# Gated attention: a loop over single heads becomes 32 unrolled steps of two heads on different rows of the array

**Profile.** One profiled execution on the slowest core, in us unless ns is written; L12 is line 12 of the kernel. 1 busy time (PEld: TensorE's weight loads), 2 busy tenths in 40 slices (PEclk: granted clock), 3 DMA queues, 4 the chain that ended last, 5 costly groups with the idle time before them and its releaser, 6 DMA issues. The chain is left out here.

```text
span 1126.6 us, 20312 instructions
## 1 busy us (share of the span) xinstructions
PE 993.5 (88%) x7119; PEld 802.2 (71%) x7119; DVE 729.7 (65%) x1456; ACT 484.3 (43%) x1076; POOL 387.3 (34%) x417
## 2 busy tenths in 40 slices
PE   9788989897999999999998889898989884999980
PEld 5455666664788888788885678686868632999970
DVE  3476677677455555565555588787878751888855
ACT  4222344444444554555444333343434331666630
POOL 2000600001576766676661244444444314000005
PEclk9899999998999999999999999999999986999995
DMA  4000100003333343233420100000100057655513
GB/s 167 1 2 1 29 1 1 1 0 121 99 98 109 96 118 109 82 115 105 118 85 6 42 21 24 19 23 0 42 0 19 1 189 247 240 214 212 198 38 112
DMA packets 55928, 87.35 MB, mean 78 GB/s; under 512 B 4784, under 2 KB 46000, under 8 KB 53680
## 3 DMA queue, kind: packets, MB, share of 16 engines
q1 hardware_dynamic: 54320, 82.19, 22.5%
q0 software_dynamic: 1536, 4.20, 1.1%
HBM read 75.36 MB, written 11.01 MB: 77 GB/s over the span
## 5 line engine op out<-in xcount | busy, mean ns | idle before, releaser
L1519 ACT ACTIVATE e_probs<-ps,e_neg_max 128x128 f32<-128x128 f32 (+1 forms) x128 | 52.6, 416 | 112.7 <-DVE e_neg_max L1466 112.7
L1075 DVE TENSOR_TENSOR d_s_m<-ps,d_decay 128x768 f32<-128x768 f32 x64 | 58.3, 952 | 50.6 <-PE ps L1238 50.6
L120 PE MATMUL ps<-xTl,d_wh 128*128 128x512 f32 x192 | 80.2, 418 | 0.0
L129 PE MATMUL ps<-warm 128*128 128x512 bf16 x265 | 71.4, 431 | 9.5 <-PEq L984 2.8
L120 PE MATMUL ps<-xTh,d_wh 128*128 128x512 f32 x192 | 76.4, 398 | 0.0
L120 PE MATMUL ps<-xTh,d_wl 128*128 128x512 f32 x192 | 76.4, 398 | 0.0
L120 PE MATMUL ps<-wl_gated,f_wh 128*128 128x256 f32 x240 | 70.1, 292 | 2.8 <-DVE wl_gated L1818 2.0
L779 ACT ACTIVATE g_probs<-ps,g_neg_max 128x128 f32<-128x128 f32 (+1 forms) x128 | 46.8, 417 | 55.9 <-DVE g_neg_max L735 55.6
L120 PE MATMUL ps<-wh_gated,f_wh 128*128 128x256 f32 x240 | 68.4, 285 | 0.0
L120 PE MATMUL ps<-wh_gated,f_wl 128*128 128x256 f32 x240 | 68.3, 285 | 0.0
L1158 ACT ACTIVATE d_gated_hi<-d_gated 128x512 fp32r<-128x512 f32 x32 | 20.2, 632 | 110.6 <-DVE d_gated L1081 110.6
(11 more groups left out here) (359 smaller groups left out, 3302.4 us busy)
## 6 DMA issues: line engine op xcount, KB each, us to landing
f_stage<-in_w_experts SPq DMA_DIRECT2D x15, 1536.0 KB, 6.5
d_decay<-in_decay SPq DMA_DIRECT2D x32, 384.0 KB, 3.7
d_stage<-in_w_decay SPq DMA_DIRECT2D x32, 256.0 KB, 3.1
d_stage<-in_w_decay SPq DMA_DIRECT2D x32, 128.5 KB, 3.5
d_stage_v<-in_w_decay SPq DMA_DIRECT2D x32, 128.0 KB, 2.3
d_stage<-in_w_decay SPq DMA_DIRECT2D x32, 128.0 KB, 2.3
slot_rows<-warm SPq DMA_DIRECT2D x1, 3840.0 KB, 12.8
slot_outs<-f_rows SPq DMA_DIRECT2D x15, 256.0 KB, 2.2
```

Source lines behind the costliest of these rows:

```text
L120: mm = pe.matmul(out, w(k), x(k), start=(n == 0), stop=(n == 3 * len(ks) - 1))
L129: pe.matmul(out, c.warm16[:, 0:P], c.warm16[:, 0:out.shape[1]], start=True, stop=True)
L1075: dve.tensor_tensor(s_m[:, s % 2, 2 * b:2 * b + 2, :], ps[:, 2 + 2 * b:4 + 2 * b, 0:CAUSAL], decay[:], ALU.mult).then_inc(sm_ready, 1)
L1519: act.activation(probs[:, t % 4, cols], bank[:, cols], ACT.Exp, bias=neg_max[:, t % 4, b:b + 1], accum_out=sums[:, t % 4, b:b + 1]).then_i ...
```

**Old kernel.**

| what | us |
|---|---|
| median of 3 runs (1127.27 to 1127.97) | 1127.7 |
| the profiled execution: its time, its span | 1128.49, 1126.6 |
| DVE begins to pick the first key/value tile, a second, the last | 125.80, 128.30, 141.01 |
| a tile of 256 on DVE: two products (starts), two sums of 0.6 (starts), two copies | 125.80 and 126.15, 126.59 and 127.12, 127.75 |
| first maxima on DVE; the third layer's preparation starts on all engines | 150.08; 262.3 |
| last exponential ends; last output is added | 254.96; 262.06 |
| engines busy in 150 to 200: PE, DVE, ACT | 46.35, 36.57, 24.64 of 50 |
| engines busy in 200 to 206, where the loop's two rounds meet: PE, DVE, ACT | 3.93, 3.16, 0.69 of 6 |

**Computes.**

```python
def _L0_ffn_ref(x, W_gate, W_qkv):                 # B, T = 4, 256; C = 256
    H, hd = 16, 16
    gating = jax.nn.softmax(x @ W_gate.T, axis=-1)
    idx = jnp.argmax(gating, axis=-1)
    indicator = jax.nn.one_hot(idx, H, dtype=gating.dtype)
    gating_top1 = indicator * jnp.max(gating, axis=-1, keepdims=True)
    q, k, v = jnp.split(x @ W_qkv.T, 3, axis=-1)       # k, v as (B, T, H, hd)
    k_shared = jnp.einsum('bth,bthd->btd', indicator, k)
    v_shared = jnp.einsum('bth,bthd->btd', gating_top1, v)
    att = jnp.einsum('bhqd,bkd->bhqk', q, k_shared) * (1.0 / math.sqrt(hd))
    att = jnp.where(causal[None, None, :, :], att, -jnp.inf)
    att = jax.nn.softmax(att, axis=-1)
    y = jnp.einsum('bhqk,bkd->bhqd', att, v_shared)
    return y.transpose(0, 2, 1, 3).reshape(B, T, C)

x = _layernorm(x + _L0_attn_ref(x, ...))
x = _layernorm(x + _L0_ffn_ref(x, L0_ffn_W_gate, L0_ffn_W_qkv))    # the stage of the change
x = _layernorm(x + _L1_attn_ref(x, ...))
x = _layernorm(x + _L1_ffn_ref(x, ...))
```

**Modification.** The loop and its counter arithmetic go; 32 steps are written out, each with two heads. The heads of a pair lie on different groups of 32 rows (partitions) of the queries and keys, so the eight copies of the keys become two, one for even and one for odd heads, and a matmul of the scores takes 32 rows, not 128. A step has two banks for its scores (two pairs in turn), one instruction for two heads in the maxima, four exponentials, and one bank for each head's turned probabilities; the first head's are copied by DVE, the second's by ACT. DVE picks key and value with one sum, the spreading of keys goes to ACT, the second half of the keys is turned within steps 3 and 5, and the warming matmuls ahead of the loop go. The output's copy has one bank, not two.

```diff
-    SLOTS = 2
-    ITEMS = SLOTS * H0
-    QUADS = ITEMS // 4
-    PAD = 32
+    ROWS = PAD = 32
+    SPREAD = P + HD0
+    PER = H0 // 2
+    STEPS = BATCH * PER
+    QUADS = STEPS // 2
+    KEPT, KEPT_T = 3, 4
...
-        k_rows = sb("k_rows", [P, 8, TOK])
+        picked = sb("picked", [P, 2, 2, H0, HD0])
+        kv_tok = sb("kv_tok", [P, NT, 2, PAD])
+        k_pad = sb("k_pad", [P, NT, 2 * SPREAD])
+        k_par = sb("k_par", [P, 2, TOK])
         q_all = c.xT
...
-        v_seq = sb("v_seq", [P, SLOTS, TPB, PAD])
...
-        probsT = sb("probsT", [P, 8, CAUSAL])
...
+        def banks(n):
+            return 2 * (n % 2)
+
+        def heads(n):
+            quad, par = n % PER // 2, n % 2
+            return [(4 * quad + par, par, 2 * (quad % 2), quad // 2), (4 * quad + par + 2, par, 2 * (quad % 2) + 1, quad // 2)]
+
+        def out_bank(b, t):
+            return ps[:, 0 if b == BATCH - 1 and t == 1 else 7, :]
...
-            give_lead(pool, pool_sems)
-            pool.memset(c.scratch[:], 0.0).then_inc(padded, 1)
-            pool.memset(v_pad[:], 0.0).then_inc(padded, 1)
-            pool.wait_ge(padded, LEAD + 2)
-            pool.memset(v_pad[:, :, HD0:HD0 + 1], 1.0).then_inc(padded, 1)
-            pool.memset(k_rows[:], 0.0).then_inc(padded, 1)
+            pool.memset(kv_tok[:], 0.0).then_inc(padded, 1)
+            pool.memset(k_pad[:], 0.0).then_inc(padded, 1)
+            pool.wait_ge(padded, 1)
+            pool.memset(kv_tok[:, :, 1, HD0:HD0 + 1], 1.0).then_inc(padded, 1)
...
+
+            def pick(t):
+                dve.wait_ge(kv_ps, t + 1)
+                kv = ps[:, 5 + t % 3, :].rearrange("p (a h d) -> p a h d", a=2, h=H0)
+                for a, hot in enumerate((one_hot, top_hot)):
+                    mul = dve.tensor_tensor(picked[:, t % 2, a], kv[:, a], hot[:, t, :].unsqueeze(2).broadcast_to((P, H0, HD0)), ALU.mult)
+                mul.then_inc(picked_ps, 1)
+
+            def gather(t):
+                dve.wait_ge(picked_ps, t + 1)
+                dve.tensor_reduce(kv_tok[:, t, :, 0:HD0], picked[:, t % 2].rearrange("p a h d -> p a d h"), X, ALU.add).then_inc(kv_ready, 1)
+
+            def maxima(n):
+                dve.wait_ge(s_ps, n + 1)
+                need(dve, p_ready, n - 3)
+                pair = ps[:, banks(n):banks(n) + 2, :]
+                dve.tensor_reduce(neg_max[:, n % 4, 0], pair[:, :, 0:P], X, ALU.max, negate=True)
+                dve.tensor_reduce(neg_max[:, n % 4, 1], pair[:, :, P:CAUSAL], X, ALU.max, negate=True).then_inc(nm_ready, 1)
+
+            def copy_turned(n):
+                dve.wait_ge(t_ps, n + 1)
+                need(dve, pv_ps, (n - KEPT_T) // 2 + 1)
+                dve.tensor_copy(probsT[:, n % KEPT_T, 0], ps[:, 4, 0:CAUSAL]).then_inc(pT_ready, 1)
+
+            def outputs(b, t):
+                seq = TPB * b + t
+                turned = out_bank(b, t).rearrange("p (h r) -> p h r", h=H0)
+                dve.wait_ge(o_turned, seq + 1)
+                dve.reciprocal(rsum[:, t, :], turned[:, :, HD0]).then_inc(rs_ready, 1)
+                dve.wait_ge(rs_ready, seq + 1)
+                dve.tensor_tensor(o_tok[:, t], turned[:, :, 0:HD0], rsum[:, t, :].unsqueeze(2).broadcast_to((P, H0, HD0)), ALU.mult).then_inc(o_scaled, 1)
+                dve.wait_ge(o_scaled, seq + 1)
+                dve.tensor_tensor(c.y[:, seq, :], o_tok[:, t].rearrange("p h d -> p (h d)"), c.x[:, seq, :], ALU.add)
+
             for t in range(NT):
-                dve.wait_ge(kv_ps, LEAD + t + 1)
-                kv = ps[:, 5 + t % 3, :].rearrange("p (a h d) -> p a h d", a=2, h=H0)
-                dve.tensor_tensor(picked[:, 0], kv[:, 0], one_hot[:, t, :].unsqueeze(2).broadcast_to((P, H0, HD0)), ALU.mult)
-                dve.tensor_tensor(picked[:, 1], kv[:, 1], top_hot[:, t, :].unsqueeze(2).broadcast_to((P, H0, HD0)), ALU.mult).then_inc(picked_ps, 1)
-                dve.wait_ge(picked_ps, LEAD + t + 1)
-                dve.tensor_reduce(v_pad[:, t, 0:HD0], picked[:, 1].rearrange("p h d -> p d h"), X, ALU.add)
-                link(dve.tensor_reduce(k_tok[:, t, :], picked[:, 0].rearrange("p h d -> p d h"), X, ALU.add))
...
-            with dve.Fori(0, BATCH // SLOTS) as i:
...
+                pick(t)
+                gather(t)
+            for n in range(STEPS + 2):
+                if n < STEPS:
+                    maxima(n)
+                if n >= 2:
+                    copy_turned(n - 2)
+                for b in range(BATCH - 1):
+                    if n in (PER * b + 12, PER * b + 14):
+                        outputs(b, (n - PER * b - 12) // 2)
+            for t in range(TPB):
+                outputs(BATCH - 1, t)
...
+            def spread_keys(t):
+                act.wait_ge(kv_ready, t + 1)
+                dst = k_pad[:, t].rearrange("p (a n) -> p a n", a=2)[:, :, 0:P].rearrange("p a (g r) -> p a g r", g=4)[:, :, :, 0:HD0]
+                for par in range(2):
+                    act.activation(dst[:, par], kv_tok[:, t, 0, 0:HD0].unsqueeze(1).broadcast_to((P, 4, HD0)), ACT.Copy).then_inc(k_ready, 1)
+
+            def turned_keys(half, par):
+                act.wait_ge(kT_ps, 2 * half + par + 1)
+                act.activation(k_par[:, par, half * 512:(half + 1) * 512], ps[:, 7 if half else 2 + par, :], ACT.Copy).then_inc(kT_ready, 1)
+
+            def exps(n):
+                need(act, t_ps, n - KEPT + 1)
+                act.wait_ge(nm_ready, n + 1)
+                for t, cols in enumerate((slice(0, P), slice(P, CAUSAL))):
+                    for i in range(2):
+                        ex = act.activation(probs[:, n % KEPT, i, cols], ps[:, banks(n) + i, cols], ACT.Exp, bias=neg_max[:, n % 4, t, i:i + 1])
+                ex.then_inc(p_ready, 1)
+
+            def copy_other(n):
+                act.wait_ge(t_ps, n + 1)
+                need(act, pv_ps, (n - KEPT_T) // 2 + 1)
+                act.activation(probsT[:, n % KEPT_T, 1], ps[:, 5, 0:CAUSAL], ACT.Copy).then_inc(other_ready, 1)
+
+            def copy_out(half):
+                act.wait_ge(pv_ps, 2 * half + 2)
+                need(act, o_turned, half // 2 * TPB)
+                act.activation(o_sb[:, half % 2, :], ps[:, 6, :], ACT.Copy).then_inc(o_ready, 1)
+
+            for t in range(4):
+                spread_keys(t)
+            for par in range(2):
+                turned_keys(0, par)
+            for t in range(4, NT):
+                spread_keys(t)
+            for n in range(STEPS + 2):
+                if n < STEPS:
+                    exps(n)
+                if n >= 2:
+                    copy_other(n - 2)
+                if n in (3, 5):
+                    turned_keys(1, (n - 3) // 2)
+                if n >= 6 and (n - 6) % 4 == 0:
+                    copy_out((n - 6) // 4)
+            copy_out(2 * BATCH - 1)
...
+            def turn_keys(half, par):
+                pe.wait_ge(k_ready, 2 * 4 * (half + 1))
+                if half and par:
+                    pe.wait_ge(kT_ready, 2 * half + 1)
+                for tile in range(4):
+                    mm = pe.transpose(ps[:, 7 if half else 2 + par, tile * P:(tile + 1) * P], k_pad[:, 4 * half + tile, par * P:(par + 1) * P], c.ident)
+                mm.then_inc(kT_ps, 1)
+
+            def masks(n):
+                need(pe, p_ready, n - 1)
+                for i in range(2):
+                    pe.matmul(ps[:, banks(n) + i, 0:CAUSAL], c.ident16[:], c.neg16[:], start=True, stop=False)
+
+            def turn(n):
+                pe.wait_ge(p_ready, n + 1)
+                need(pe, pT_ready, n)
+                need(pe, other_ready, n)
+                for i in range(2):
+                    for k in range(3):
+                        mm = pe.transpose(ps[:, 4 + i, k * P:(k + 1) * P], probs[:, n % KEPT, i, k * P:(k + 1) * P], c.ident)
+                mm.then_inc(t_ps, 1)
+
+            def scores(n):
+                at = n // PER * SEQ
+                pair = [(ps[:, banks(n) + i, :], slice(ROWS * g, ROWS * (g + 1)), par, m) for i, (_, par, g, m) in enumerate(heads(n))]
+                for bank, rows, par, m in pair:
+                    pe.matmul(bank[:, P:CAUSAL], q_all[rows, m, at + P:at + SEQ], k_par[rows, par, at:at + SEQ], start=False, stop=False)
+                for bank, rows, par, m in pair:
+                    mm = pe.matmul(bank[:, 0:P], q_all[rows, m, at:at + P], k_par[rows, par, at:at + P], start=False, stop=True)
+                mm.then_inc(s_ps, 1)
+
+            def values(quad):
+                pe.wait_ge(pT_ready, 2 * quad + 2)
+                pe.wait_ge(other_ready, 2 * quad + 2)
+                need(pe, o_ready, quad // 2)
+                b = quad // 4
+                out = ps[:, 6, quad % 2 * SEQ:(quad % 2 + 1) * SEQ]
+                kept = [((2 * quad + q % 2) % KEPT_T, q // 2) for q in range(4)]
+                for q, (slot, i) in enumerate(kept):
```

(154 more changed lines are left out.)

20 lines of the change are left out of this document (8 added, 12 removed).

**Forecast.** A ring of waits through TensorE, DVE and ACT was to bound the loop: 9 us less there, 1 to 2 given back, 8 less at the start, up to 1 at the tail, about 16.5 in sum: 1111 us, range 1101 to 1120.

**Effect.** The kernel now needs 1.7% less time.

The changed kernel takes 1108.4 us (median of 4 runs, 1105.67 to 1110.76) against 1127.49 us before (4 runs): a ratio of 0.9831, 95% interval 0.9814 to 0.9848, 19.1 us less. The profiled execution took 1105.67 us, its span is 1103.9 us. The stage of the change ends at 244.9 in the span, not at 262.3; counted from the start of the layer norm ahead of it (103.2 in both) it takes 141.8 us, not 159.1.

A forecast was written before the change was run, and what follows sets the result against it.

The forecast's parts named there:

- The pace of a step: In the loop, a ring of waits through TensorE, DVE and ACT takes 6.1 us over two steps, 3.05 a step.
- Two heads side by side: In a step's score matmuls, two heads run on different 32-row groups at once, taking about 0.65 us.
- The loop's sum: Over the loop, thirty-one steps take 95 us against 104, 9 less; output and key turnings give back 1 to 2.
- the likeliest case: For the whole kernel, 1111 us; faster by over 0.2% had chance 0.91.
- The start: Ahead of the loop, a tile is picked in about 1.9 us, not 2.1; first maxima near 142, not 150: 8 less.
- The end: At the stage's tail, a saving of up to 1 us.
- The way to a slower kernel: In the loop, TensorE gets half its clock: 4.4 us a step, about 1152 us; slower by over 0.2% had chance 0.07.

**Why the prediction was right, and where it was not.**

The time was forecast at 1111 us with 1101 to 1120; it came to 1108.4, 19.1 us less than before. The main cause of the gain is that two stretches without exponentials became shorter or went away. The first is the stage's start: the first exponential comes 11.5 us earlier (139.3, not 150.8), because VectorE gets through the picking of keys and values sooner and nothing stands between the last tile and the first step. The second is the gap between the loop's two rounds: 10.1 us lay between the last maxima of the first round and the first of the second (196.76 and 206.89), 8.6 more than between two heads. The steps themselves run at about the old pace: two steps take 5.96 us, four heads took 6.11. With a stretch at half the clock, the rest of the loop is 1.5 us longer than before, so the loop gave 7.1 us in all (103.7 became 96.6), and its end gave back 1.2. Together that is 17.4 of the 19.1 us; the stage itself went from 159.1 to 141.8 us. Of the start, 3.0 us are shown by a run of their own, with the spreading of the keys back on VectorE; the rest of the start and the gap are read from the two timelines, and no run isolates them. The rest of the difference of two single profiles lies behind the stage and comes and goes: two profiles of the changed kernel end 4.5 us apart with stages of 141.8 and 141.4 us.

- **The pace of a step: right.** The prediction had the step set by a circle of waits and not by an engine's load: turning, values, masks and scores, maxima, exponentials, ScalarE's copy, 6.1 us for two steps. Measured 5.96. Its terms add up to 6.19, and two of them missed in opposite directions: masks and scores took 1.29 us (194.97 to 196.26), not 1.0, the values 0.78, not 1.04. With only the order on ScalarE turned round, the copy ahead of the exponentials, the kernel took 1092.66 us, 16.8 less, two steps took 4.86 us, and the 13.3 us that the turnings had waited for that copy between 153 and 235 were gone. With both copies on VectorE it took 1098.57 us. So the split of the copy between the two engines, as it was ordered, cost some 11 us against leaving it on VectorE: it was the part of the change that held the rest back.
- **Two heads side by side: right, the term too small.** The prediction took 0.65 us for the scores of a step; it was 0.85, against 1.51 with both heads on the same rows. In that variant the circle was 6.60 us and the median 1130.74 us, no faster than before the change. Its profiled stage is 23.6 us longer: 10 are the serial scores, 11 lie in the first steps, which ran at half the clock for longer (30 us at 1.2 GHz, 9 in the changed kernel), and 2.7 at the end, where the clock fell again. The Trainium skill, "TensorE: Matmul & The Clock Gate", section "The mechanism", says that a weight load overlaps with running matmuls only when their row groups differ. The traces agree in so far as the weight loads start in pairs on different rows, where the four of the 256-column scores are busy for 0.30 us, and one by one on the same rows, where they are busy for 0.72. They do not bear out the "only": on the same rows, too, a load starts at 214.13, inside the record of the matmul before it (214.02, 0.48 us), though the ends of matmuls in these records are modelled.
- **The loop's sum: right by errors that met.** Expected were 95 us and 1 to 2 more for the turnings of outputs and keys, against 104 before; from first to last exponential it was 96.6. From first to last maxima (95.65) it is 31 steps of 2.98, which are 92.4, then 0.44 more in each of the six steps in which outputs are turned, and 0.7 more in the first seven steps. The step that failed is the assumption of full clock in the likeliest case. The change takes away the warming matmuls ahead of the loop, TensorE sat idle for 3.37 us before the third step, and from 141 to 150 it ran at 1.2 GHz. With fourteen warming matmuls put into that gap the clock stayed at 2.4 GHz there, and from first to last exponential were 93.2 us, not the 96.3 of the changed kernel beside it. The reading of the loop before was off too: the prediction spread 104 us over 64 heads, 1.6 each, and put some 5 us between the rounds. It was 8.6, and a head within a round took 1.51. So the loop's gain is this gap, and hardly the step.
- **The start: right in kind, too small.** Expected 8 us, measured 11.5. The pace of a tile was put at 1.9 us and was 1.74 (one sum of 1.04 us for two of 0.6, and the spreading on ScalarE), where it had been 2.17. With the spreading back on VectorE the first exponential came 3.0 us later, which shows that this chain is on the path. From the last tile's pick to the first maxima went 9.1 us before and 1.7 after (141.01 to 150.08, 136.53 to 138.23). The timelines show why, first the kernel before, then the changed one:

```profile
144.03 2.87 DVE L722 COPY g_k_rows<-ps 32x512 f32<-32x512 f32 x4 [0.85 <-PE ps L818]
...
147.22 1.89 PE L129 MATMUL ps<-warm 128*128 128x512 bf16 x8 [1.16 <-ACT g_k_rows L771]
...
148.95 0.33 PE L832 MATMUL ps<-neg,ident 128*128 128x384 bf16 x1
```

```profile
136.39 0.70 PE L856 MATMUL ps<-g_k_par,xT 32*128 32x256 f32 x4
...
138.23 0.41 DVE L726 TENSOR_REDUCE g_neg_max<-ps 128x2 f32<-128x256 f32 x1
```

  Before, the second half of the keys was turned, copied and followed by warming matmuls, all ahead of the first mask. After, the first two steps need only the first half, so their scores are made while VectorE still picks the last tiles. The term that was left out is 1.4 us at the entry: TensorE's first product starts at 113.53 and not at 114.96. The increments that raised its semaphores for the loop are gone from that place, and they are the likely reason, but no run puts them back alone.
- **The end: wrong sign.** Expected up to 1 us less, measured 1.2 us more from the last exponential's start to the end of the stage (7.8 became 9.0). Why was not isolated; what the profile shows is that this last step has two heads' turnings and copies in it.
- **The way to a slower kernel: not taken, but seen in part.** It said that TensorE, idle for a quarter of each step, would be granted half its clock throughout, and that the kernel would take 1152 us. In the steps from 153 to 235 TensorE was idle for 13.7 of 82 us and the clock was 1.00. The clock fell only after single idle stretches of microseconds, and cost some 3 us, not 41.

**What to carry to other kernels.**

Where several engines run fixed orders in turn, write down the circle of waits through them before shares of load: which work stands ahead of the one that the next engine waits for. Moving a copy to the idler engine lost time here because it queued behind 1.35 us of exponentials; put ahead of them, the same copy gave 16.8 us. And look at the serial parts, ahead of a loop and between its rounds, as closely as at the loop's steps: here they gave the whole gain and the steps next to nothing, and warming taken away from them can be owed again in the first steps.

**What the runs showed that was not expected.**

- The stretch at 1.2 GHz was not of one length, and a busy TensorE did not end it quickly: 9 us (141 to 150) in the changed kernel behind 3.37 us of idle time, 17 us (143 to 160) with the spreading on VectorE, of which the first 3 are the end of an idle stretch of 5.47, and 30 us (143 to 173) behind only 2.06 us with both heads on the same rows, where TensorE's records fill 29.78 of the 30 us.
- The same wait did not always bring the clock down. At the loop's end TensorE is idle for 2.24 us ahead of a turning. In both profiles of the changed kernel the next six turnings still took 0.88 us, at a clock of 1.00; with the warming matmuls before the third step, and with the spreading on VectorE, they took 1.54 us, and the end of the stage came 1.7 us later.
- TensorE's wait at the head of the stage, put down to "issue" by the profile, was 1.65 us with nine semaphore increments at the head of its program; without them the idle time before its first product was 0.30 us. Other engines lost theirs too, and no run isolates it.
